# Gated cross-attention blocks on one core: VectorE's router sums and LayerNorm roots put in other places, GpSimd's split of the second block's weights moved to the end of its loop

## The chip, the core and the metric

One NeuronCore of a Trainium2 chip runs the whole program. It has TensorE (PE in the profile, its weight loads PEld), VectorE (DVE), ScalarE (ACT), GpSimd (POOL) and SyncE (SP, which here only issues DMAs). Each engine works through its own instructions in program order and waits on semaphores for the others. The metric is the device time of one execution in microseconds (us); lower is better.

## The reference, cut to what matters

```python
x = x + tanh(g_xattn[0]) * L0_xattn(layernorm(x), ctx, ...)   # 16 heads, softmax, output projection
x = x + tanh(g_ffn[0])   * L0_ffn(layernorm(x), Wg, Wu, Wd, Wr, temperature)
x = x + tanh(g_xattn[1]) * L1_xattn(layernorm(x), ctx, mask, ...)   # one head
x = x + tanh(g_ffn[1])   * L1_ffn(layernorm(x), wg, w1, w2)   # top-1 switch, 8 experts

def L0_ffn(x, Wg, Wu, Wd, Wr, temperature):       # 8 experts, all of them on every token
    weights = routing_weights(x, Wr, temperature) # sigmoid, zone test, two best, normalised
    h = silu(x @ Wg[e]) * (x @ Wu[e])             # for each expert e
    return sum_e weights[:, e] * (h @ Wd[e])
```

x is 16 sequences of 128 tokens and 256 columns, all in float32.

## The kernel before

Every float32 product is made of three matmuls on a rounded (high) part and a rest (low) part, so each activation and each weight has to be split: a copy to the rounded type, then a subtraction.

The first block runs as 17 **steps**, b = 0 to 16. In step b the attention scores of sequence b are made in two units (u = 2b and 2b+1, 8 heads each), and the output of sequence b-1 is projected, added to x (`add_residual`) and normalised (`norm1`, which ends with the write at L1035). Each group of four sequences, once through, is the input of eight experts. From step 4 on, a step also runs two experts: n = `fa` = 2(b-4)-1 and n = `fb` = 2(b-4). Expert n has halves m = 0, 1. `gate_up(n, m)` on PE makes a gate product (bank GA) and then an up product (bank UP), six matmuls of 512 columns each; ACT applies silu to the first, DVE multiplies by the second (`h_mult`, L1154), ACT rounds the product (`h_high`), and the rest is made by `h_low` on DVE (L1163) or, for experts 8 to 24, on GpSimd (L2320). PE may not overwrite UP before `h_mult` has read it. `down(n, half)` follows, and DVE adds the weighted result to x (`accumulate`, L1174).

The order of work is written out by hand for each engine. The parts that the change touches:

- **Routing.** Step b = 4, 8, 12, 16 is the last of a group: its router logits are made there. In step b+1 (5, 9, 13; `chosen` in the code) DVE turns them into expert weights by three chains of tiny operations on 128x32 numbers: `zones` (nine, L1226 to L1231), `two_best` (seven, L1191 to L1236), `expert_weights`. After step 16 the same stands in straight code.
- **Input norm of a pair of sequences, ahead of its use.** `norm_at(b)` names the pair h that is normalised in step b: pair 4 in step 4, 5 in step 7, 6 in step 8, 7 in step 11. It consists of moments on DVE (`moments0`), the reciprocal root, and `normalise0` on DVE. In the steps listed in `ROOTS` (8 and 11) the root is made by GpSimd (`root0(b)`, 16 operations on 128x1); in steps 4 and 7 by DVE (`root0()`, 11 operations on 128x2, L263 to L268). GpSimd signals `rooted`.
- **GpSimd's queue.** In each step it makes two diagonal matrices for the score shift (`diagonals`, L2277), splits the weights of the experts to come while n < 8 (`gate_up_split(n)`, `down_split(n)`: casts L2285 and subtractions L2288; PE's `gate_up(n, 0)` waits for all of `gate_up_split(n)`), masks keys (`k_masks`, L2269), adds a bias to x (`x_with_bias`, L2347) and makes the rests of the hidden rows (`h_low`).
- **Weights of the second block.** `second_weights_split` (L2354 cast, L2356 subtraction, 128x1536) stands in step 14. After the loop GpSimd makes `ctx_low(0)` (L2421) and the value bias (L2434). PE's first product of the second block, `k1_project(0)`, stands behind `gate_up(25, 0)` and waits for both the split and `ctx_low(0)`:

```python
            gate_up(25, 0)
            k1_project(0)
            gate_up(25, 1)
            xa_transpose(0)
            down(24, 0)
```

Of the kernel before, what the change touches and what calls it, by code (L numbers as in the profile page):

```python
# [8 lines left out]
ALU = mybir.AluOpType  # L9
# [8 lines left out]
B, S, D = 16, 128, 256  # L18
# [3 lines left out]
GB = 4  # L22
# [78 lines left out]
def block_kernel(nc, x, ctxT, maskf, mask0, gx, gf, wa0, bcols, bv0, bo0, w0, wrs, temp, wa1, bv1,  # L101
                 w1, w2, const, out, slots, kept):
    with ExitStack() as ctx:
# [280 lines left out]
        def norm_at(b):  # L384

            if routed_at(b) is not None:
                h = b // 2 + 2
            elif b % 2 and routed_at(b - 1) is None:
                h = (b + 1) // 2 + 1
            else:  # L390
                h = NH
            return h if h < NH else 0

        ROOTS = [b for b in range(2 * GB, STEPS) if norm_at(b)]

        def runs(n):
            return 0 <= n < NF
# [591 lines left out]
        def _(dve):  # L989
# [64 lines left out]
            def root0():  # L1054
                reciprocal_root(dve, step, mv[:, 0:2, 1:2].rearrange("p n o -> p (n o)"), rstd[:, 0:2], newton[:, 0:2])
# [263 lines left out]
            for b in range(GB, STEPS):  # L1319
# [12 lines left out]
                    stats_a(1, GB)  # L1332
                if b == GB:
                    small_ready()
                if chosen is not None:
                    zones(chosen)
                if runs(fa):
                    h_mult(fa, 0)
                if b <= B:
                    o_low(b - 1)  # L1340
                if norm_at(b):
                    if b in ROOTS:
                        moments0_for_gpsimd(norm_at(b))
                    else:
                        moments0(norm_at(b))
                if chosen is not None:
                    two_best(chosen)
                elif runs(fa - 1):
                    accumulate(fa - 1, 0)
                if runs(fa):  # L1350
                    h_low(fa, 0)
                    h_mult(fa, 1)
                if b <= B:
                    add_residual(b - 1)
                if runs(fa):
# [9 lines left out]
                    maximum(2 * b + 2)  # L1365
                if group is not None or b % 2 and b <= B:
                    x1_low(b - 1)
                if norm_at(b) and b not in ROOTS:
                    root0()
                if b == B - 1:  # L1370
                    for g in range(2):
                        moments_a(g, GB * g)
# [3 lines left out]
                if b <= B and group is None and b % 2 == 0:  # L1376
                    x1_low(b - 1)
                if norm_at(b):
                    if b in ROOTS:
                        dve.wait_ge(rooted, ROOTS.index(b) + 1)  # L1380
                    normalise0(norm_at(b))
                if chosen is not None:
                    accumulate(fa - 1, 1)
# [872 lines left out]
        def _(pool):  # L2256
# [80 lines left out]
            def root0(b):  # L2337

                n = ROOTS.index(b)
                pool.wait_ge(mom, 2 * n + 2)  # L2340
                pool.wait_ge(ln0, 2 * norm_at(b))
                root_of_both()
                pool.sem_inc(rooted, 1)

            def x_with_bias(b):
                pool.wait_ge(ln0, b + 1)
                pool.tensor_tensor(x_all[:, b, 0:D], x_all[:, b, 0:D], bo0r, ALU.add).then_inc(xb_ok, 1)  # L2347

            def second_weights_split():
                pool.wait_ge(s_wa1, 16)  # L2350
                pool.wait_ge(pj_k, 2 * NH)
                pool.wait_ge(pj_v, NH)
                pool.wait_ge(pj_q, 2 * NH)
                pool.tensor_copy(wa[0][:, 0:3, :, :], wa1_raw).then_inc(s_wa1_hi, 1)  # L2354
                pool.wait_ge(s_wa1_hi, 1)
                pool.tensor_tensor(wa[1][:, 0:3, :, :], wa1_raw, wa[0][:, 0:3, :, :], ALU.subtract).then_inc(s_wa1_lo, 1)  # L2356

            ctx0_low(0)
            pool.wait_ge(s_const, 16)
# [6 lines left out]
            for b in range(STEPS):  # L2366
                fa, fb = experts_of(b)
                nxt = (b + 1) // 2 + 1
                if b < B:
                    diagonals(2 * b + 1)  # L2370
                if 0 <= fa < E:
                    down_split(fa)
                if b % 2 and nxt < NH:
                    ctx0_low(nxt)
                if 0 < fb < E:
                    gate_up_split(fb)
                if b > GB:
                    h_low(fa, 0)
                if b in ROOTS:
                    root0(b)  # L2380
                if 0 < b < B:
                    x_with_bias(b)
                if b > GB:
                    h_low(fa, 1)
                if b + 1 < B:
                    diagonals(2 * b + 2)
                if b == B - 2:
                    second_weights_split()
                if b > GB:
                    h_low(fb, 0)  # L2390
                if b == 0:
                    pool.wait_ge(s_bo, 1)
                    x_with_bias(b)
                if b == 1:
                    router_ready()
                if b == 2:
                    pool.wait_ge(s_bo, 3)
                    pool.dma_start(slots[0:T, :].rearrange("(t p) c -> p t c", p=P),
                                   fill[:, :].rearrange("p (o c) -> p o c", o=1).to_broadcast([P, T // P, ROW])
                                   ).then_inc(s_disp, 16)  # L2400
                if 0 < fb < E:
                    down_split(fb)
                if b % 2 and nxt < NH:
                    k_masks(nxt)
                if b > GB:
                    h_low(fb, 1)
                if b == GB - 1:
                    gate_up_split(0)
                    down_split(0)
                elif 0 < fb + 1 < E:  # L2410
                    gate_up_split(fb + 1)

            def split_w1(g, i):
# [108 lines left out]
```

## Time and profile before

| | before |
|---|---|
| median of 3 runs | 703.35 us (700.91 to 706.11) |
| the profiled execution itself | 703.35 us |
| its span, first to last instruction | 701.6 us |
| PE busy | 629.4 us (90%) |
| PE weight loads busy | 534.2 us (76%) |
| DVE busy | 470.3 us (67%) |
| ACT busy | 385.7 us (55%) |
| POOL busy | 305.6 us (44%) |
| mean granted TensorE clock | 0.969 of full speed |
| chain that ended last | PE 62%, DVE 25%, issue 7%, ACT 4% |

Busy time is the sum over an engine's instructions; the chain is followed back from the last instruction to what released each one. On PE, step 4 begins near 80 us, step 7 near 166 us, step 8 near 197 us and step 13 near 333 us; the straight code behind step 16 begins near 432 us.

### The profile page before, as it was taken

The page shows a single profiled execution, that of the slowest core. Times are in us where ns is not written, and L with a number is a line of the kernel's source. Part 1 is how long each engine was busy: PE and PEld are TensorE (multiplying, and loading weights), DVE is VectorE, ACT ScalarE, POOL GpSimd, SP SyncE. Part 2 cuts the span into 40 slices and gives each one's busy share as a digit, 9 for nine tenths or more (in the row PEclk, how much of TensorE's full clock was granted, in tenths as well). Part 3 has the DMA queues.
Part 4 walks back from the last instruction along what each step waited for, and adds up shares of the span by engine and source line. Part 5 has one row for each costly group of instructions (what it writes and reads, how often), then busy time and mean ns, then how long its engine had stood idle before and what let it go on. Part 6 is the DMA issues. An engine that isn't in the chain of part 4 may idle for free.

```text
span 701.6 us, 12831 instructions
## 1 busy us (share of the span) xinstructions
PE 629.4 (90%) x4574; PEld 534.2 (76%) x4574; DVE 470.3 (67%) x1220; ACT 385.7 (55%) x610; POOL 305.6 (44%) x336
## 2 busy tenths in 40 slices
PE   4768688899798999999999889899988989999995
PEld 4546467788687788887788777889877764999995
DVE  6996988777966956656956654648557784555552
ACT  4333356577566767776757525444465432665751
POOL 3463846669683353743246224011041422454642
PEclk9988979999989999999999999999999999999998
DMA  7501232443634233423434343334222173945600
GB/s 195 183 16 66 74 135 84 166 171 137 240 150 146 95 121 133 139 91 122 165 121 161 140 151 135 121 126 161 91 93 104 44 266 117 311 172 182 222 16 29
DMA packets 43480, 94.54 MB, mean 135 GB/s; under 512 B 3535, under 2 KB 24399, under 8 KB 42400
## 3 DMA queue, kind: packets, MB, share of 16 engines
q1 hardware_dynamic: 41360, 87.64, 36.5%
q0 software_dynamic: 2064, 6.16, 2.5%
q8 instruction: 33, 0.54, 0.3%
q14 instruction: 23, 0.19, 0.1%
HBM read 72.96 MB, written 21.04 MB: 134 GB/s over the span
## 4 chain that ended last, share of the span: by engine, by line
PE 62%; DVE 25%; issue 7%; ACT 4%; DMA 1%; ACTq 0%; POOL 0%; SPq 0%; DVEq 0%; POOLq 0%
PE psum L1679 40%; PE psum L2236 7%; PE psum L1795 2%; PE psum L2163 2%; PE psum L1765 2%; DVE x_all L1174 2%; DVE work L1154 2%; PE psum L1759 2%; DVE work L1138 1%; DVE work L1035 1%; PE psum L1742 1%; DVE work L1139 1%; DVE arena L1163 1%; PE psum L1802 1%; PE psum L1719 1%
## 5 line engine op out<-in xcount | busy, mean ns | idle before, releaser
L1679 PE MATMUL psum<-arena 128*128 128x256 f32 (+1 forms) x2544 | 438.6, 330 | 24.3 <-DVE x_all L1174 7.0
L1679 PEld LDWEIGHTS psum<-arena 128*128 128x128 f32 x2544 | 375.7, 194 | 69.8 <-issue 8.2
L2277 POOL TENSOR_TENSOR diag<-neg_ident,work 128x1024 fp32r<-128x1024 f32 x32 | 60.9, 1904 | 106.7 <-DVE work L1101 99.6
L1154 DVE TENSOR_TENSOR work<-work,psum 128x512 f32<-128x512 f32 x64 | 43.8, 685 | 68.8 <-PE psum L1679 48.6
L2320 POOL TENSOR_TENSOR arena<-work,arena 128x512 fp32r<-128x512 f32 x34 | 43.8, 1289 | 91.5 <-ACT arena L669 91.5
L669 ACT ACTIVATE arena<-work 128x512 fp32r<-128x512 f32 x64 | 40.3, 630 | 64.4 <-DVE work L1154 57.0
L1174 DVE SCALAR_TENSOR_TENSOR x_all<-psum,w_exp,x_all 128x256 f32<-128x256 f32 x128 | 55.8, 477 | 28.5 <-PE psum L1679 27.9
L662 ACT ACTIVATE work<-psum 128x512 f32<-128x512 f32 x64 | 38.1, 595 | 36.5 <-PE psum L1679 35.9
L2236 PE MATMUL psum<-arena 128*128 128x256 f32 x384 | 47.9, 284 | 0.0
L623 ACT ACTIVATE work<-psum 128x1024 f32<-128x1024 f32 x32 | 32.9, 1027 | 26.5 <-PE psum L1765 22.2
L2236 PEld LDWEIGHTS psum<-arena 128*128 128x128 f32 x384 | 46.5, 191 | 0.0
L1101 DVE TENSOR_REDUCE work<-psum 128x8 f32<-128x1024 f32 x32 | 38.9, 1216 | 7.8 <-PE psum L1742 7.7
L627 ACT ACTIVATE psum<-hide 128x1024 f32<-128x1024 bf16 x42 | 42.5, 1014 | 0.0
L959 ACT ACTIVATE arena<-psum 128x256 fp32r<-128x256 f32 x64 | 22.2, 388 | 36.4 <-PE psum L1679 36.4
L1632 DVE SCALAR_TENSOR_TENSOR arena<-psum,arena 128x256 fp32r<-128x256 f32 x64 | 25.2, 420 | 20.9 <-ACT arena L959 20.7
L2288 POOL TENSOR_TENSOR arena<-work,arena 128x256 fp32r<-128x256 f32 (+1 forms) x64 | 39.0, 642 | 0.0
L2434 POOL TENSOR_TENSOR x_all<-x_all,biasr 128x256 f32<-128x256 f32 x16 | 11.2, 735 | 62.0 <-ACT work L687 62.0
L2417 POOL TENSOR_TENSOR arena<-work,arena 128x2048 fp32r<-128x2048 f32 x7 | 32.6, 4653 | 11.5 <-ACT arena L806 11.5
L2459 POOL DMA_INDIRECT out<-work,out_idx x16 | 15.9, 992 | 48.0 <-DVE work L1648 45.9
L1759 PE MATMUL psum<-arena 32*128 32x256 f32 x384 | 32.5, 302 | 2.5 <-DVE arena L1094 2.5
L662 ACT ACT_TABLE_LOAD x26 | 33.4, 1283 | 0.5
L806 ACT ACTIVATE arena<-work 128x2048 fp32r<-128x2048 f32 x16 | 30.4, 1903 | 0.0
(211 smaller groups left out, 884.6 us busy)
## 6 DMA issues: line engine op xcount, KB each, us to landing
arena<-kept SPq DMA_DIRECT2D x24, 1024.0 KB, 5.6
work<-in_w SPq DMA_DIRECT2D x16, 1024.0 KB, 7.6
kept<-arena SPq DMA_DIRECT2D x8, 1536.0 KB, 6.0
arena<-kept SPq DMA_DIRECT2D x24, 512.0 KB, 4.9
work<-in_w SPq DMA_DIRECT2D x8, 768.0 KB, 8.2
slots<-fill POOLq DMA_DIRECT2D x1, 2080.0 KB
work<-in_ctxT SPq DMA_DIRECT2D x8, 256.0 KB, 3.0
work<-in_ctxT SPq DMA_DIRECT2D x4, 512.0 KB, 5.6
```

What stands on the lines that cost most here:

```text
L627: act.activation(ps[:, bank:bank + 2, :].rearrange("p j (h q) -> p (j h) q", q=P), hide[:, m:m + 1, :].to_broadcast([P, 8, P]), ACT.Copy). ...
L662: act.activation(gu[i % 2], ps[:, GA, :], ACT.Silu).then_inc(sl, 1)
L669: act.activation(hT[n % 2][0][:, m, :], gu[i % 2], ACT.Copy).then_inc(hh, 1)
L1101: dve.tensor_reduce(mx[u % 2], ps[:, MX:MX + 2, :].rearrange("p j (h k) -> p (j h) k", k=P), AX.X, ALU.max).then_inc(mx_ok, 1)
L1154: dve.tensor_tensor(gu[i % 2], gu[i % 2], ps[:, UP, :], ALU.mult).then_inc(hm, 1)
L1174: ins = dve.scalar_tensor_tensor(x_all[:, g * GB + t, 0:D], ps[:, DN, j * D:(j + 1) * D], w_exp[g % 2][:, t, e:e + 1], x_all[:, g * GB + t ...
L1679: mm = pe.matmul(dst, left(i, k), right(j, k), start=(n == 0), stop=(n == 3 * K2 - 1))
L1759: pe.matmul(ps[:, ST + j, m * 256:(m + 1) * 256], kT[h % 2][i][r:r + 32, m, t:t + P], qM[h % 2][jj][r:r + 32, m, :, t:t + P], start=False, ...
L2236: mm = pe.matmul(ps[:, bank, j * D:(j + 1) * D], h4[i][a][:, f, j * P:(j + 1) * P], w4[i][b][:, 1, f * D:(f + 1) * D], start=(f == 0 and n ...
L2277: pool.tensor_tensor(diag, neg_ident[:, :].rearrange("p (o q) -> p o q", o=1).to_broadcast([P, 8, P]), mx[u % 2].rearrange("p (h o) -> p h ...
L2288: pool.tensor_tensor(w2s[i][1][:, c:c + step], raw[i][:, c:c + step], w2s[i][0][:, c:c + step], ALU.subtract).then_inc(low, 1)
L2320: pool.tensor_tensor(hT[n % 2][1][:, m, :], gu[i % 2], hT[n % 2][0][:, m, :], ALU.subtract).then_inc(hl, 1)
```

## The change

It has four edits, all in the order of instructions.

1. `ROOTS` now begins with step 4: the roots of steps 4 and 7 go from DVE (11 operations each) to GpSimd (16 each). In GpSimd's queue `root0(b)` stands ahead of `x_with_bias(b)` and `diagonals(2b+2)`. DVE waits for `rooted` ahead of `normalise0`. GpSimd's own wait on `ln0` is now that the norm of the previous entry of `ROOTS` has been used.
2. In steps 5, 9 and 13 `zones` goes behind `h_mult(fa, 0)` and `o_low`.
3. In the same steps `two_best` goes behind `h_mult(fa, 1)`.
4. `second_weights_split` goes from step 14 to behind the last step, ahead of `ctx_low(0)`; what it waits for stays.

```diff
-        ROOTS = [b for b in range(2 * GB, STEPS) if norm_at(b)]
+        ROOTS = [b for b in range(GB, STEPS) if norm_at(b)]
...
-                if chosen is not None:
-                    zones(chosen)
                 if runs(fa):
                     h_mult(fa, 0)
                 if b <= B:
                     o_low(b - 1)
                 if norm_at(b):
-                    if b in ROOTS:
-                        moments0_for_gpsimd(norm_at(b))
-                    else:
-                        moments0(norm_at(b))
+                    moments0_for_gpsimd(norm_at(b))
                 if chosen is not None:
-                    two_best(chosen)
+                    zones(chosen)
                 elif runs(fa - 1):
                     accumulate(fa - 1, 0)
                 if runs(fa):
                     h_low(fa, 0)
                     h_mult(fa, 1)
+                if chosen is not None:
+                    two_best(chosen)
                 if b <= B:
                     add_residual(b - 1)
...
-                if norm_at(b) and b not in ROOTS:
-                    root0()
...
                 if norm_at(b):
-                    if b in ROOTS:
-                        dve.wait_ge(rooted, ROOTS.index(b) + 1)
+                    dve.wait_ge(rooted, ROOTS.index(b) + 1)
                     normalise0(norm_at(b))
...
                 pool.wait_ge(mom, 2 * n + 2)
-                pool.wait_ge(ln0, 2 * norm_at(b))
+                if n:
+                    pool.wait_ge(ln0, 2 * norm_at(ROOTS[n - 1]) + 2)
                 root_of_both()
...
-                if b == B - 2:
-                    second_weights_split()
...
+            pool.wait_ge(s_wa1, 16)
+            pool.wait_ge(pj_k, 2 * NH)
+            pool.wait_ge(pj_v, NH)
+            pool.wait_ge(pj_q, 2 * NH)
+            pool.tensor_copy(wa[0][:, 0:3, :, :], wa1_raw).then_inc(s_wa1_hi, 1)
+            pool.wait_ge(s_wa1_hi, 1)
+            pool.tensor_tensor(wa[1][:, 0:3, :, :], wa1_raw, wa[0][:, 0:3, :, :], ALU.subtract).then_inc(s_wa1_lo, 1)
```

DVE's queue in step 13, as a difference (L1107 and L1110 are `o_normalise`, L1154 `h_mult`, L1116 `o_low`, L1226 to L1231 `zones`, L1191 to L1236 `two_best`, L1126 `add_residual`):

```order
 L1107 RECIPROCAL work<-psum 128x16
 L1110 TENSOR_TENSOR work<-psum,work 128x256
+L1154 TENSOR_TENSOR work<-work,psum 128x512
+L1116 TENSOR_TENSOR arena<-psum,arena 128x256
 L1226 TENSOR_TENSOR work<-work 128x32
...
 L1231 SCALAR_TENSOR_TENSOR work<-work 128x32
 L1154 TENSOR_TENSOR work<-work,psum 128x512
-L1116 TENSOR_TENSOR arena<-psum,arena 128x256
 L1191 TENSOR_REDUCE work<-work 128x4
...
 L1236 TENSOR_TENSOR work<-work 128x32
-L1154 TENSOR_TENSOR work<-work,psum 128x512
 L1126 SCALAR_TENSOR_TENSOR x_all<-psum,tgate,x_all 128x256
```

Both multiplications have moved up: the first is now ahead of `zones`, the second between `zones` and `two_best`. Steps 5 and 9 read alike, but for the `h_low` that DVE makes in step 5.

GpSimd's queue in step 7, before (the end of `gate_up_split(6)`, `x_with_bias(7)`, `diagonals(16)`, `down_split(6)`, `k_masks(5)`, `gate_up_split(7)`):

```order
L2288 TENSOR_TENSOR arena<-work,arena 128x256 x4
L2347 TENSOR_TENSOR x_all<-x_all,biasr 128x256
L2277 TENSOR_TENSOR diag<-neg_ident,work 128x1024
L2285 CAST arena<-work 128x128 x4
L2288 TENSOR_TENSOR arena<-work,arena 128x128 x4
L2269 TENSOR_TENSOR arena<-arena,parity 128x512 x2
L2285 CAST arena<-work 128x256 x4
L2288 TENSOR_TENSOR arena<-work,arena 128x256 x4
```

and now (the changed kernel's own line numbers, five or six lower):

```order
L2282 TENSOR_TENSOR arena<-work,arena 128x256 x4
L2324 TENSOR_SCALAR work<-work 128x1 x2
L2325 TENSOR_SCALAR work<-work 128x1 x2
L2328 TENSOR_SCALAR rscratch<-work 128x1 x2
...
L2329 TENSOR_SCALAR work<-rscratch,work 128x1 x2
L2342 TENSOR_TENSOR x_all<-x_all,biasr 128x256
L2271 TENSOR_TENSOR diag<-neg_ident,work 128x1024
L2279 CAST arena<-work 128x128 x4
L2282 TENSOR_TENSOR arena<-work,arena 128x128 x4
L2263 TENSOR_TENSOR arena<-arena,parity 128x512 x2
L2279 CAST arena<-work 128x256 x4
L2282 TENSOR_TENSOR arena<-work,arena 128x256 x4
```

The 16 operations of the root (four of the eight pairs are shown) stand ahead of everything that GpSimd still has to do for step 7 and of the split for expert 7.

GpSimd's queue at the end of the loop, before (seven `h_low`, `ctx_low(0)`, the value bias; the two split operations stand further up, in step 14):

```order
L2277 TENSOR_TENSOR diag<-neg_ident,work 128x1024
L2354 CAST arena<-work 128x1536
L2356 TENSOR_TENSOR arena<-work,arena 128x1536
L2320 TENSOR_TENSOR arena<-work,arena 128x512 x2
...
L2320 TENSOR_TENSOR arena<-work,arena 128x512 x7
L2421 TENSOR_TENSOR arena<-work,arena 128x1024
L2434 TENSOR_TENSOR x_all<-x_all,biasr 128x256 x8
```

and now:

```order
L2271 TENSOR_TENSOR diag<-neg_ident,work 128x1024
L2314 TENSOR_TENSOR arena<-work,arena 128x512
L2342 TENSOR_TENSOR x_all<-x_all,biasr 128x256
L2314 TENSOR_TENSOR arena<-work,arena 128x512 x7
L2401 CAST arena<-work 128x1536
L2403 TENSOR_TENSOR arena<-work,arena 128x1536
L2412 TENSOR_TENSOR arena<-work,arena 128x1024
L2425 TENSOR_TENSOR x_all<-x_all,biasr 128x256 x8
```

The cast and the subtraction now stand between the last `h_low` and `ctx_low(0)`. ACT's and PE's queues are unchanged.

## Rows read from the trace of the kernel before

**Rows 1.** Timeline of PE, steps 7 and 8: start, duration, operation, [idle before, releaser].

```profile
189.78 1.81 PE L1679 MATMUL psum<-arena 128*128 128x512 f32 x6 [2.25 <-DVE work L1154]
193.03 1.11 PE L1701 MATMUL psum<-cst,work 128*128 128x128 f32 x4 [1.43 <-DVE arena L1075]
...
196.63 1.70 PE L1795 MATMUL psum<-work 128*32 128x128 f32 x32
...
200.10 3.00 PE L1679 MATMUL psum<-arena 128*128 128x512 f32 x12
```

**Rows 2.** Timeline of DVE, step 7.

```profile
184.27 1.75 DVE L263 TENSOR_SCALAR work<-work 128x2 f32<-128x2 f32 x1
...
189.04 0.69 DVE L1154 TENSOR_TENSOR work<-work,psum 128x512 f32<-128x512 f32 x1
```

**Rows 3.** Timeline of POOL, steps 7, 8 and 11.

```profile
175.91 3.73 POOL L2288 TENSOR_TENSOR arena<-work,arena 128x256 fp32r<-128x256 f32 x4
...
184.10 1.90 POOL L2277 TENSOR_TENSOR diag<-neg_ident,work 128x1024 fp32r<-128x1024 f32 x1 [3.76 <-DVE work L1101]
...
191.78 2.04 POOL L2269 TENSOR_TENSOR arena<-arena,parity 128x512 fp32r<-128x512 f32 x2 [3.18 <-ACT arena L601]
...
195.15 3.24 POOL L2288 TENSOR_TENSOR arena<-work,arena 128x256 fp32r<-128x256 f32 x4
...
205.35 0.46 POOL L2330 TENSOR_SCALAR work<-work 128x1 f32<-128x1 f32 x2 [0.72 <-DVE work L1052]
...
211.61 0.72 POOL L2347 TENSOR_TENSOR x_all<-x_all,biasr 128x256 f32<-128x256 f32 x1 [0.18 <-POOL work L2335]
...
289.00 0.47 POOL L2330 TENSOR_SCALAR work<-work 128x1 f32<-128x1 f32 x2
...
294.34 0.74 POOL L2347 TENSOR_TENSOR x_all<-x_all,biasr 128x256 f32<-128x256 f32 x1 [0.18 <-POOL work L2335]
```

**Rows 4.** Timeline of DVE, step 13.

```profile
337.14 0.42 DVE L1110 TENSOR_TENSOR work<-psum,work 128x256 f32<-128x256 f32 x1
337.49 1.07 DVE L1226 TENSOR_TENSOR work<-work 128x32 f32<-128x32 f32 x1
...
340.36 0.69 DVE L1154 TENSOR_TENSOR work<-work,psum 128x512 f32<-128x512 f32 x1
```

**Rows 5.** Timeline of PE, step 13.

```profile
336.57 3.01 PE L1679 MATMUL psum<-arena 128*128 128x512 f32 x12
...
350.42 1.68 PE L1679 MATMUL psum<-arena 128*128 128x256 f32 x12 [0.26 <-DVE x_all L1174]
```

**Rows 6.** Timeline of DVE, the zone sums in step 9 and after step 16.

```profile
232.59 0.97 DVE L1228 TENSOR_SCALAR work<-work 128x4 f32<-128x4 f32 x1
...
439.63 0.18 DVE L1226 TENSOR_TENSOR work<-work 128x32 f32<-128x32 f32 x1
```

**Rows 7.** Timeline of POOL, step 14 and behind the last step.

```profile
377.91 1.47 POOL L2354 CAST arena<-work 128x1536 fp32r<-128x1536 f32 x1
379.46 3.50 POOL L2356 TENSOR_TENSOR arena<-work,arena 128x1536 fp32r<-128x1536 f32 x1
...
432.88 2.38 POOL L2421 TENSOR_TENSOR arena<-work,arena 128x1024 fp32r<-128x1024 f32 x1
```

**Rows 8.** Timeline of PE, behind the last step.

```profile
435.37 2.96 PE L1679 MATMUL psum<-arena 128*128 128x512 f32 x12 [0.54 <-issue]
439.05 3.02 PE L1679 MATMUL psum<-arena 128*128 128x512 f32 x12 [0.71 <-ACT work L662]
```

**Rows 9.** Timeline of PE, at the end of step 3.

```profile
78.90 1.08 PE L1701 MATMUL psum<-cst,work 128*128 128x128 f32 x4 [3.15 <-DVE work L1035]
```

**Rows 10.** Windows: stretch, its us, busy of PE, PEld, DVE, ACT, POOL, clock, DMA.

```profile
78.50:81.90 3.40, 3.00 (x37) 2.22 (x38) 3.02 (x12) 0.60 (x1) 3.40 (x7) 0.50 0.02 5
...
191.20:197.90 6.70, 5.27 (x42) 4.57 (x44) 4.54 (x8) 3.39 (x7) 6.12 (x10) 0.50 0.66 241
...
372.00:396.00 24.00, 24.00 (x194) 20.69 (x191) 15.73 (x40) 16.75 (x22) 14.90 (x10) 1.00 0.50 178
```

More of the change, by code:

```diff
@@ L2347, in x_with_bias @@
                 pool.tensor_tensor(x_all[:, b, 0:D], x_all[:, b, 0:D], bo0r, ALU.add).then_inc(xb_ok, 1)
[L2349 to L2356, printed above, removed]
             ctx0_low(0)
```

## The prediction

> **What bounds the kernel now.** I began with the chain that ended last: 62% of it lies on PE and 25% on DVE, so the question at each edited place is whether PE waits there, and for whom. The timeline of PE gives this as the idle time in brackets. Then I followed the queue of the engine it waits for, and at last the granted clock, as PE's waits here have a second price. Four places matter.
>
> Step 7: PE stands idle for 2.25 us ahead of an up product and for 1.43 us ahead of the transposes of pair 5 [rows 1]. DVE is the cause: its root runs from 184.27 to 189.04, and only then comes the `h_mult(6, 0)` for which PE waits [rows 2]. GpSimd has time of its own in that step, 3.76 and 3.18 us [rows 3].
>
> Steps 5, 9 and 13: DVE is the chain there. In step 13 it goes from `o_normalise` straight into `zones` at 337.49 and into `h_mult(17, 0)` at 340.36 [rows 4], and runs without a break until `accumulate(16, 0)`, for which PE waits 0.26 us at 350.42 [rows 5].
>
> Step 14: PE is busy for 24.00 of 24.00 us around the split of the weights [rows 10].
>
> Behind the last step: `ctx_low(0)` on GpSimd ends at 432.88 + 2.38 = 435.26, and `k1_project(0)` on PE starts at 435.37 after 0.54 us idle [rows 7, 8]. The view calls the wait "issue", but the 0.1 us between the two says that GpSimd released it.
>
> **The change part by part.** The profiled execution took 703.35 us, which is also the median, so the sum is made on 703.35.
>
> Root of step 4: it leaves DVE, but PE has no wait there that ends on it; cover is PE's own unbroken run of products after the wait for the last norm. GpSimd was idle then too. Nothing, from -0.5 to +0.5 us.
>
> Root of step 7: GpSimd ends `gate_up_split(6)` at 175.91 + 3.73 = 179.64. A root takes it 211.61 - 205.35 = 6.26 us or 294.34 - 289.00 = 5.34 us [rows 3]; I take 5.4, near the shorter, and keep the longer for the range. So the root ends at 185.0, and `h_mult(6, 0)`, which no longer stands behind it on DVE, comes at about 184.3. PE's gate product had ended at 189.78 - 2.25 = 187.53, so both of its waits go. At full clock PE would then need 1.5 us for the up product (half of the 3.0 us that twelve take) and half of 196.63 - 193.03 = 3.6 us for what follows, as that ran at half clock [rows 1, 10]: `values(7)` at 190.8. From there to `gate_up(7, 0)` it took 3.47 us, of which 1.3 at half clock, so some 2.85: PE is ready for expert 7 at 193.7, 6.4 us earlier.
>
> But `gate_up(7, 0)` waits for GpSimd's split, and the root now stands ahead of it. `x_with_bias` ends at 185.7, the diagonal at 187.6; `down_split(6)` took 191.78 - 3.18 - 186.00 = 2.6 us, so 190.2; the masks and `gate_up_split(7)` took 195.15 + 3.24 - 191.78 = 6.6 us, so 196.8 (197.7 with the longer root) [rows 3]. PE started expert 7 at 200.10 before. The gain is therefore 3.3 to 2.4 us, I take -3.0, and PE gets a new wait of 196.8 - 193.7 = 3.1 us, for GpSimd instead of DVE. If GpSimd kept up, it would be -6.4; these are the ends.
>
> `zones` behind `h_mult(fa, 0)`: in step 13 the up product ends at 336.57 + 3.01 = 339.58 [rows 5], so `h_mult` comes 0.8 us earlier. But DVE is free at 337.56, and has nothing before it: it now idles for 2.0 us, which `zones` used to fill. The first operation of `zones` took 1.07 us there and 0.18 us where GpSimd was not at work [rows 4, 6]; that 0.9 us falls into the idle time now. So DVE ends its chain 1.1 us later. On top, GpSimd's `h_low` for experts 9 and 17 starts just after `h_mult` and `h_high`, thus during `zones` and `two_best`, and can hold these up by as much as 1.2 us. I take +1.5 for step 13 (0.9 to 2.4). In step 9 the idle is the same, but a second held operation (0.97 against about 0.18 [rows 6]) also falls away: +0.9 (0.3 to 1.5). Step 5 is like 13, with GpSimd busy before and after: +1.0 (0.3 to 1.5). PE waited for the end of this chain before (0.26 us in step 13), so all of it reaches PE, 3.4 us in total. That PE starts the second up product earlier buys nothing: it only waits later.
>
> The Trainium skill's SBUF — State Buffer, Who interferes with whom, says that a DVE instruction with two SBUF inputs and a GpSimd instruction that reads SBUF hold a shared port for the whole instruction, and the later one waits. The 1.07 against 0.18 us fit it. Its Perfetto Trace Analysis, Optimizing Scalar/DVE Operations, adds that moving work between these two engines might therefore not help; that is rival F.
>
> Split taken out of step 14: 1.47 and 3.50 us leave GpSimd's queue [rows 7]. PE had no idle there [rows 10]: nothing, 0 to -0.3 us. The rests that were queued behind it come earlier, and nobody waits for them.
>
> Split put behind the last step: from 377.91 to the end of the subtraction at 382.96 it took 5.05 us. It now stands between the last `h_low`, which ends at 432.9, and `ctx_low(0)`, so this ends at 440.3 and `k1_project(0)` starts at 440.4 and not at 435.37 [rows 7, 8]. Queued behind it on PE are `gate_up(25, 1)`, the transposes and all of the second block. Of the 5.0 us the 0.71 us that PE waited for silu at 439.05 are absorbed: +4.3 (4.0 to 5.0). DVE's zone distance, which ACT needs for that silu, is held up by GpSimd as well, but has until 443.4.
>
> Clock: PE's clock was granted at half for 3.4 us after an idle of 3.15 us, and for 6.7 us after the idles of step 7 [rows 9, 10]. Two of the new idles are of that size: 3.1 us in step 8 and 440.4 - 434.8 = 5.6 us behind the last step. Half clock for 3.4 us costs 1.7 us where PE is dense, as it is behind both: +3.4 (0 to +6.8). The half clock that step 7 already pays is in its term above.
>
> The Trainium skill's TensorE: Matmul & The Clock Gate, What's actually happening, states that the throttled state is the default and activity releases it; the rows agree.
>
> The sum: 0 - 3.0 + 3.4 + 0 + 4.3 + 3.4 = +8.1, so 711.4 us.
>
> **The rivals.**
>
> A. The clock stays full behind both new idles. For it: two cases in the rows are few to go by. Against it: the new idles are as long as the longest of these or longer. 711.4 - 3.4 = 708.0.
>
> B. More half clock: the idle in steps 5 and 13 gathers in one place ahead of the late DVE operations and drops the clock there, and the long idle at the end costs double. Three more times 1.7: 716.5.
>
> C. The reorder of `zones` pays, which puts the result on the other side. Its mechanism: PE gets `h_mult` 0.8 us earlier in each of three steps (-2.4), and DVE's chain ends no later since `zones` runs free of GpSimd. It decides at 0.26 us: if DVE ends later by more than that, PE waits. With -3.0 in step 7, +4.3 at the end and no half clock in step 8 or at the end: 703.35 - 1.1 = 702.2.
>
> D. GpSimd keeps up in step 7, since its root runs in its idle time, and `gate_up(7, 0)` starts when PE is ready: -6.4 in place of -3.0, and no idle in step 8 (-1.7). Against it: 6.6 us of masks and splits stand between `k_high` and that product. 706.3.
>
> E. `k1_project(0)` is not held by GpSimd, that is the change does not do there what its order says: the "issue" is something else. 711.4 - 4.3 - 1.7 = 705.4.
>
> F. The moved root gains nothing. Its sixteen operations and DVE's take turns in step 7 as `zones` and the diagonal do in step 13 (1.07 for 0.18 us), and stretch the root and the splits behind it by 3 us, until `gate_up_split(7)` ends at 199.8. For it: the root of step 8 took 0.9 us longer than that of step 11 [rows 3]. Against it: that is 0.9 and not 3. 711.4 + 3.0 = 714.4.
>
> **How the numbers follow.** The forecast has 0.40, with its own range of 709 to 714; A 0.18, B 0.12, C, D and E 0.08 each, F 0.06. The range must leave out no more than 2 in 10: 704 to 717 leaves out most of C and the upper part of B. About 1% (7 us) is what a measurement of this kernel can tell from no change; the bounds are 696.3 and 710.4. Slower by more than that are about four fifths of the forecast, B, F and a little of A: 0.51. Faster by more than it is only the far end of C: 0.04. The rest is 0.45.
>
> **What would show it.** In the changed kernel's profile: no wait of PE for DVE L1154 in step 7, and in its place a wait of about 3 us ahead of `gate_up(7, 0)`, with GpSimd's last split of expert 7 ending just before it. DVE idle for 2 us ahead of `h_mult(fa, 0)` in steps 5, 9 and 13, and PE's waits for L1174 there longer by 1 to 1.5 us. No change around step 14. PE idle for some 5.5 us ahead of `k1_project(0)`. Half clock behind that and in step 8. What would make it wrong: GpSimd's queue longer or shorter than its rows of before add up to, as its operations stretch and shrink with what DVE does; and the clock.

## The result

| | before | changed |
|---|---|---|
| median | 702.79 us (700.91 to 706.11, 4 runs) | 721.62 us (718.70 to 723.15, 4 runs) |
| profiled execution, its span | 703.35, 701.6 us | 720.77, 719.0 us |
| PE busy | 629.4 us | 636.8 us |
| mean granted clock | 0.969 | 0.958 |

The ratio is 1.0251, 95% interval 1.0212 to 1.0289: about 18 us slower. That lies above the range of 704 to 717, on the side that the forecast had named.

**Steps 7 and 8.** The timeline of PE in the changed kernel (start, duration, operation, [idle before, releaser]) answers [rows 1]:

```profile
192.78 0.66 PE L1695 MATMUL psum<-cst,work 128*128 128x128 f32 x4 [1.70 <-DVE arena L1075]
...
194.94 1.08 PE L1789 MATMUL psum<-work 128*32 128x128 f32 x32
...
200.13 4.24 PE L1673 MATMUL psum<-arena 128*128 128x512 f32 x12 [2.09 <-POOL arena L2282]
```

The wait for L1154 is gone, `values(7)` comes 1.7 us earlier, and `gate_up(7, 0)` waits for GpSimd. POOL's timeline there, the root and the last split of expert 7, answers [rows 3]:

```profile
182.27 0.47 POOL L2324 TENSOR_SCALAR work<-work 128x1 f32<-128x1 f32 x2
...
187.73 0.75 POOL L2342 TENSOR_TENSOR x_all<-x_all,biasr 128x256 f32<-128x256 f32 x1 [0.18 <-POOL work L2329]
...
197.30 2.78 POOL L2282 TENSOR_TENSOR arena<-work,arena 128x256 fp32r<-128x256 f32 x4
```

The start at 200.13 equals that of before, but the changed kernel had come into step 6 2.5 us late. So the step gained 2.5 us. PE's waiting did not fall by it: it was 3.8 us in step 7 before (2.25 and 1.43 in [rows 1], the rest small), and is 1.8 us in the step and 2.09 us ahead of `gate_up(7, 0)` now. The gain is clock. The stretch from 191.2 to 197.9 that ran at half clock before [rows 10] runs at full clock now; the 32 products of `values(7)`, for one, take 1.08 us and not 1.70. But half clock follows the new wait: the product at 200.13 took 4.24 us and not 3.00.

**Step 13.** DVE's timeline answers [rows 4]. `h_mult(17, 0)` waits, and `zones` and `two_best` come behind it:

```profile
343.24 0.43 DVE L1110 TENSOR_TENSOR work<-psum,work 128x256 f32<-128x256 f32 x1
345.79 0.69 DVE L1154 TENSOR_TENSOR work<-work,psum 128x512 f32<-128x512 f32 x1 [2.12 <-PE psum L1673]
...
348.60 0.67 DVE L1193 TENSOR_TENSOR work<-work,cst 128x32 f32<-128x32 f32 x1
...
351.47 1.27 DVE L1195 TENSOR_TENSOR work<-work 128x32 f32<-128x32 f32 x1
...
353.23 0.48 DVE L1126 SCALAR_TENSOR_TENSOR x_all<-psum,tgate,x_all 128x256 f32<-128x256 f32 x1
```

PE's timeline in the same step answers [rows 5]:

```profile
356.95 0.44 PE L1814 MATMUL psum<-cst,work 128*128 128x128 f32 x2 [1.56 <-DVE work L1035]
358.97 2.93 PE L1673 MATMUL psum<-arena 128*128 128x256 f32 x12 [1.58 <-DVE x_all L1174]
362.96 5.24 PE L1673 MATMUL psum<-arena 128*128 128x256 f32 x31 [1.06 <-DVE x_all L1174]
```

Where PE had waited 0.26 us it now waits 1.56 + 1.58. The reorder also took waits away. These rows of PE in the kernel before, of steps 5, 9 and 13, are ones that the prediction did not count:

```profile
117.08 2.37 PE L1679 MATMUL psum<-arena 128*128 128x512 f32 x12 [0.30 <-DVE work L1154]
...
235.68 2.36 PE L1679 MATMUL psum<-arena 128*128 128x512 f32 x12 [0.71 <-DVE work L1154]
...
344.12 0.38 PE L1742 MATMUL psum<-arena 32*128 32x256 f32 x2 [0.65 <-ACT psum L627]
```

The first two are gone, and the third, which stands in all three steps, is 0.16 us. All waits counted, PE's idle time in steps 5, 9 and 13 was 3.5, 1.6 and 2.2 us before and is 5.2, 3.3 and 4.4 us now: 5.7 us more.

**Behind the last step.** POOL and then PE answer [rows 7, 8]:

```profile
445.60 1.47 POOL L2401 CAST arena<-work 128x1536 fp32r<-128x1536 f32 x1
447.15 3.42 POOL L2403 TENSOR_TENSOR arena<-work,arena 128x1536 fp32r<-128x1536 f32 x1
450.52 2.34 POOL L2412 TENSOR_TENSOR arena<-work,arena 128x1024 fp32r<-128x1024 f32 x1
```

```profile
452.97 5.38 PE L1673 MATMUL psum<-arena 128*128 128x512 f32 x13 [5.42 <-POOL arena L2412]
```

The idle of 0.54 us became 5.42 us, and the releaser that had been "issue" is named: GpSimd.

**The clock.** Windows of the changed kernel, from step 5 to 700 us, in which PE's clock was granted at half, 1.2 and not 2.4 GHz (columns as in [rows 10]; up to step 4 both kernels have the same ones):

```profile
129.90:136.80 6.90, 5.97 (x28) 5.98 (x29) 3.80 (x7) 1.99 (x4) 4.51 (x9) 0.51 0.00 1
201.60:205.00 3.40, 3.40 (x11) 2.69 (x10) 0.52 (x1) 0.76 (x2) 2.95 (x9) 0.50 0.65 257
215.30:218.70 3.40, 3.40 (x14) 3.30 (x15) 1.31 (x2) 3.37 (x3) 1.90 (x1) 0.50 0.21 77
249.40:252.80 3.40, 2.98 (x14) 2.99 (x15) 2.44 (x5) 0.00 (x0) 1.83 (x1) 0.50 0.00 0
358.60:362.00 3.40, 2.93 (x12) 2.64 (x12) 2.43 (x5) 0.00 (x1) 1.87 (x1) 0.50 0.00 0
413.20:416.70 3.50, 3.45 (x10) 2.87 (x11) 1.20 (x3) 1.12 (x2) 1.28 (x1) 0.51 0.00 0
433.70:437.10 3.40, 3.40 (x13) 2.91 (x12) 0.00 (x0) 1.97 (x5) 0.00 (x0) 0.50 0.05 16
450.80:457.60 6.80, 4.63 (x11) 3.69 (x12) 4.99 (x12) 3.44 (x6) 4.82 (x5) 0.50 0.13 39
```

A clock of 0.958 over 719.0 us is (1 - 0.958) x 2 x 719.0 = 60 us at half; before it was 43 us. Two of these windows lie behind waits that the change did not touch. The first of them in the changed kernel, at step 15:

```profile
413.25 4.62 PE L1673 MATMUL psum<-arena 128*128 128x512 f32 x18 [2.00 <-DVE work L1154]
```

In the kernel before, PE had a wait of 1.99 us at the same place, and the window behind it has the full clock:

```profile
403.60:407.10 3.50, 3.48 (x34) 3.08 (x38) 1.79 (x4) 1.75 (x3) 1.57 (x2) 1.00 0.13 16
```

Both traces hold the same 4574 matmuls, so the start of the n-th one can be set against the other. In each stretch the difference has two parts: PE stood idle for longer, or the same products took longer, which is the clock.

| stretch | PE idle, us | same products, us |
|---|---|---|
| steps 5, 9 and 13 | +5.7 | +3.7 |
| steps 7 and 8 | +0.1 | +0.5 |
| steps 15 and 16 | 0.0 | +3.1 |
| behind the last step | +4.1 | +1.9 |
| near 550 us | +0.6 | -1.8 |
| the rest | -0.7 | 0.0 |
| sum | +9.8 | +7.4 |

Near 550 us the kernel before has 3.4 us at half clock that the changed one does not. The two sums and 0.2 us ahead of the first product are the 17.4 us between the spans. The 7.4 us is also the difference of PE's busy time in the table above. It is somewhat less than half of the 17 us that were added at half clock, as not all of that time is filled with products.

### The profile page after: what moved, and what is told of

Its sections match the earlier page's. It is cut to its first block, busy times and chain, and to the rows that moved or that the text cites. A ratio compares the mean times of both kernels' runs of the same rounds, so it can differ in the third digit from the quotient of the medians.

```text
span 719.0 us, 12846 instructions
## 1 busy us (share of the span) xinstructions
PE 636.8 (89%) x4574; PEld 542.0 (75%) x4574; DVE 465.7 (65%) x1198; ACT 385.7 (54%) x610; POOL 315.2 (44%) x368
## 4 chain that ended last, share of the span: by engine, by line
PE 62%; DVE 22%; issue 6%; POOL 5%; ACT 3%; DMA 0%; ACTq 0%; DVEq 0%; SPq 0%; POOLq 0%
PE psum L1673 42%; PE psum L2230 6%; PE psum L2157 2%; PE psum L1789 2%; PE psum L1759 2%; PE psum L1753 1%; DVE work L1035 1%; DVE work L1138 1%; DVE x_all L1174 1%; DVE work L1154 1%; PE psum L1736 1%; POOL arena L2282 1%; DVE work L1139 1%; PE psum L1796 1%; POOL arena L2279 1%
## 5 line engine op out<-in xcount | busy, mean ns | idle before, releaser
L1673 PE MATMUL psum<-arena 128*128 128x256 f32 (+1 forms) x2544 | 446.8, 334 | 31.1 <-DVE x_all L1174 9.5
L1673 PEld LDWEIGHTS psum<-arena 128*128 128x128 f32 x2544 | 384.2, 198 | 76.4 <-issue 13.6
L1154 DVE TENSOR_TENSOR work<-work,psum 128x512 f32<-128x512 f32 x64 | 43.9, 686 | 90.9 <-PE psum L1673 73.1
L2230 PEld LDWEIGHTS psum<-arena 128*128 128x128 f32 x384 | 46.5, 191 | 0.0
```

What stands on the lines that cost most here:

```text
L1154: dve.tensor_tensor(gu[i % 2], gu[i % 2], ps[:, UP, :], ALU.mult).then_inc(hm, 1)
L1673: mm = pe.matmul(dst, left(i, k), right(j, k), start=(n == 0), stop=(n == 3 * K2 - 1))
L2230: mm = pe.matmul(ps[:, bank, j * D:(j + 1) * D], h4[i][a][:, f, j * P:(j + 1) * P], w4[i][b][:, 1, f * D:(f + 1) * D], start=(f == 0 and n ...
```

## The experiments

All are edits of the kernel before, where nothing else is said. Ratios are against the kernel before, run beside them, with 95% intervals.

**The roots alone.**

```diff
-        ROOTS = [b for b in range(2 * GB, STEPS) if norm_at(b)]
+        ROOTS = [b for b in range(GB, STEPS) if norm_at(b)]
```

(and the changed wait for `ln0` on GpSimd.)

> The kernel before, with the roots of steps 4 and 7 moved to GpSimd and nothing else changed. Theory (waits and clock): the wait for DVE L1154 in step 7 goes, expert 7 starts 2.5 us earlier as in the changed kernel, with a wait of about 2 us for GpSimd in its place. If that wait and its followers bring half clock as in the changed kernel (1.2 + 1.5 us) the result is 703.35 - 2.5 + 2.7, near 703.5; if the half clock there came from the other edits, 701. Rival (a clock that depends on the whole run): half clock appears in steps 15 and 16 too, +3 us, 706.

Measured: 704.86 us, ratio 1.0002 (0.9966 to 1.0038). The first reading held. Expert 7 started 2.5 us earlier relative to the steps ahead of it, and half clock behind the new wait and behind the wait of step 8 gave 2.6 us back. PE's waiting in steps 7 and 8 together is that of before within 0.2 us. Nothing showed in steps 15 and 16. The profile also holds something new, in step 6. The same DVE operation in the kernel before, and then here:

```profile
148.45 0.70 DVE L1163 TENSOR_TENSOR arena<-work,arena 128x512 fp32r<-128x512 f32 x1
```

```profile
148.45 4.34 DVE L1163 TENSOR_TENSOR arena<-work,arena 128x512 fp32r<-128x512 f32 x1
```

It started at the same time and took 3.6 us longer, and the products behind it came 2.0 us later. More on it at the end.

**zones and two_best alone**, moved as in the change.

```diff
-                if chosen is not None:
-                    zones(chosen)
                 if runs(fa):
                     h_mult(fa, 0)
...
                 if chosen is not None:
-                    two_best(chosen)
+                    zones(chosen)
...
                     h_mult(fa, 1)
+                if chosen is not None:
+                    two_best(chosen)
```

> The kernel before, with zones behind h_mult(fa, 0) and two_best behind h_mult(fa, 1), and nothing else changed. Theory: PE waits 1.8 + 1.7 + 2.5 = 5.9 us longer in steps 5, 9 and 13, and half clock of 0.7 + 1.3 + 1.1 us follows these waits: 703.35 + 9.0 = 712, and with the half clock of steps 15 and 16 too (3.1 us), if this reorder is what brings it, 715.5. Rival (only the waits count): 709. Rival C of the prediction (the reorder is no loss): 703.

Measured: 715.02 us, ratio 1.0171 (1.0119 to 1.0223), at 12 us the largest part of the change. PE's idle time in the three steps is 13.0 us against 7.2, and half clock fell behind steps 5, 9, 13 and the untouched waits of 15 and 16, as expected of the larger of the two sums.

**The split alone**, behind the last step.

```diff
-                if b == B - 2:
-                    second_weights_split()
...
+            second_weights_split()
```

> The kernel before, with the split of the second block's weights behind the last step of GpSimd's queue and nothing else changed. Theory: PE's wait ahead of k1_project(0) goes from 0.54 to about 5.4 us, +4.9, less 0.9 absorbed at the silu, plus 2.2 of half clock behind it, less 1.3 if the half clock near 550 us goes as in the changed kernel: 703.35 + 4.9 = 708.3. Rival (the split out of step 14 gives something back in steps 14 to 16): 705 or less.

Measured: 710.94 us, ratio 1.0113 (1.0068 to 1.0159), above the 708.3 expected; the profiled execution was the fastest, 707.58 us, so that its profile shows the smaller end. PE's row:

```profile
440.08 7.33 PE L1679 MATMUL psum<-arena 128*128 128x512 f32 x24 [5.41 <-POOL arena L2420]
```

435.37 became 440.08, +4.7, and up to that product nothing differs by as much as 0.5 us: taking the split out of step 14 gave nothing.

**The changed kernel with PE kept busy.**

```diff
+            def keep_clock(bank, n, cols):
+                for _ in range(n):
+                    pe.matmul(ps[:, bank, 0:cols], ident_b[:, :], ..., start=True, stop=True, ...)
...
+                keep_clock(GA, warm, 2 * P)     # in gate_up(fb, 0): 26, 14, 14 in steps 5, 9, 13
...
+            keep_clock(0, 24, 4 * P)
             k1_project(0)
```

> The changed kernel, with PE kept busy by products whose result is not used: 26, 14 and 14 of 256 columns ahead of the second gate product in steps 5, 9 and 13, and 24 of 512 columns ahead of k1_project(0). All waits of the changed kernel stay as they are. Theory (the clock costs several us beyond the waits): the half clock behind these four places goes, 0.7 + 1.3 + 1.1 + 2.2 = 5.3 us, and perhaps that of steps 15 and 16 with it: 716, down to 713. Rival (waits alone explain it, the clock is hidden): no change, 721. If the added products themselves delay PE, they show as a later start of the second gate product: above 721.

Measured: 719.53 us, ratio 1.0239 (1.0170 to 1.0309): 1 to 2 us below the changed kernel, which the interval does not separate from nothing. In the profile the half clock at 129.9, 249.4 and 450.8 is gone, and PE gained 2.6, 1.3 and 1.9 us there, where 0.7, 1.3 and 2.2 were expected. In step 13 it is not gone: 6.8 us of half clock stand at 358.0, where the changed kernel has 3.4, and PE lost 1.3 us. Another 6.8 us stand at 429.7 and 3.4 us at 566.2, and in step 6 one L1163 took 4.33 us. Over its 4 executions the mean time at half clock is 55 us, against 63 us of the changed kernel, and little came of these 8 us. As a proof by total time it is inconclusive.

**zones alone**, `two_best` right behind it and ahead of `h_mult(fa, 1)`.

```diff
                 if chosen is not None:
+                    zones(chosen)
                     two_best(chosen)
```

> The kernel before, with zones behind h_mult(fa, 0), directly ahead of two_best, which stays where it was. Theory (what costs is the idle time of about 2.1 us that zones used to fill, at the head of DVE's chain): PE's waits for L1035 and L1174 in steps 5, 9 and 13 grow by 1.7 to 2.5 us each as with both moved, and the time is that of both moved, 712 to 715. Rival (two_best behind h_mult(fa, 1) is what makes the chain late): near the kernel before, 704.

Measured: 710.79 us, ratio 1.0083 (1.0052 to 1.0114), 6 us over the kernel before: the reorder of `zones` costs, but less than the 712 to 715 expected. PE's idle time grew by 1.9, 0.6 and 1.1 us in steps 5, 9 and 13, and only step 5 reached the 1.7 to 2.5 us of the theory.

**two_best alone**, behind `h_mult(fa, 1)`, with `zones` in its old place.

```diff
-                if chosen is not None:
-                    two_best(chosen)
-                elif runs(fa - 1):
+                if chosen is None and runs(fa - 1):
                     accumulate(fa - 1, 0)
                 if runs(fa):
                     h_low(fa, 0)
                     h_mult(fa, 1)
+                if chosen is not None:
+                    two_best(chosen)
```

> The kernel before, with two_best behind h_mult(fa, 1) and zones ahead of h_mult(fa, 0) as before. Theory: DVE does the same work up to the norm with no new idle time ahead of it, so PE's waits for L1035 and L1174 stay within 0.5 us: 703 to 705. Rival: a wait for the second product's own end puts idle time into DVE's chain here as well, 1 us in each of three steps and a clock drop or two behind it: 708 to 710.

Measured: 711.98 us, ratio 1.0126 (1.0089 to 1.0164). Here my theory fell: `two_best` costs by itself, as the rival said, and more than its 708 to 710. PE's idle time grew by 0.7, 1.6 and 1.4 us in the three steps. The profiled execution was the fastest of four, 706.79 us, so it shows the smaller end. DVE's timeline of step 13 in that kernel shows how:

```profile
340.77 0.69 DVE L1154 TENSOR_TENSOR work<-work,psum 128x512 f32<-128x512 f32 x1
341.37 0.42 DVE L1116 TENSOR_TENSOR arena<-psum,arena 128x256 fp32r<-128x256 f32 x1
343.58 0.69 DVE L1154 TENSOR_TENSOR work<-work,psum 128x512 f32<-128x512 f32 x1 [1.79 <-ACT work L662]
...
345.31 1.17 DVE L1235 TENSOR_TENSOR work<-work 128x32 f32<-128x32 f32 x1
...
346.73 0.48 DVE L1126 SCALAR_TENSOR_TENSOR x_all<-psum,tgate,x_all 128x256 f32<-128x256 f32 x1
```

The chain as a whole is best read from `o_normalise` (L1110) to the residual (L1126) of step 13. "Held" is what the small operations of `zones` and `two_best` took above their 0.19 us; gaps under 0.1 us are not counted as idle.

| kernel | L1110 to L1126 | DVE idle in it | held by GpSimd | PE idle, steps 5 + 9 + 13 |
|---|---|---|---|---|
| before | 7.5 us | 0 | 2.1 us | 7.2 us |
| zones alone | 8.9 | 2.1 | 1.3 | 11.0 |
| two_best alone | 9.2 | 1.8 | 1.9 | 10.9 |
| both (the change) | 10.0 | 2.1 | 2.4 | 12.9 |

DVE was busy without a break in this chain before: operations taken from ahead of a product that isn't ready leave idle time of their own length, up to the wait. With `zones` alone the chain is 1.4 us longer: 2.1 us of idle time, less 0.9 us since the first operation is no longer held by the diagonal. Moving both makes it 1.1 us longer still, although the idle time is the same, since both `h_low` of GpSimd now run beside 128x32 operations: the second one holds L1195 for 1.1 us. With `two_best` ahead of `h_mult(fa, 1)` the second `h_low` runs beside the 128x1 operations of the norm, and these are not held. In the total, moving both (10 to 12 us by its two measurements) is clear of `zones` alone (6 us), but not of `two_best` alone (9 us).

**The roots, with PE kept busy** ahead of `gate_up(7, 0)`: 16 unused products of 256 columns.

```diff
+                if n == GB + 3 and m == 0:
+                    pe.wait_ge(sl, i)
+                    keep_clock(GA, 16, 2 * P)
```

> The kernel before, with the roots moved to GpSimd, and 16 products of 256 columns whose result is not used on PE in the wait ahead of gate_up(7, 0). Theory (the moved root gains 2.5 us of waiting, and half clock behind the new wait takes it back): the half clock behind gate_up(7, 0) goes, 1.1 us, and perhaps that of step 8 too, 1.5 us: 700.5 to 702. Rival (GpSimd's own queue is the bound until well into step 8, so the clock there is hidden): 703.5, as without them.

Measured: 704.58 us, ratio 0.9990 (0.9968 to 1.0012). In its profile no half clock stands in step 8, and the two places cost 2.6 us less than with the roots alone, as expected. The total shows about 0.8 us, which does not separate the two readings; the profiled execution lost 6.8 us of half clock at 143.2 and a held L1163 of 5.42 us at 138.66.

**The split, with PE kept busy** ahead of `k1_project(0)`.

> The kernel before, with the split of the weights behind the last step, and 24 products of 512 columns whose result is not used on PE ahead of k1_project(0). GpSimd ends at the same time. Theory: half clock of 6.8 us behind k1_project(0) goes, 2 to 3 us less than without them, 707 to 708 by the median where without them it was 710.9. Rival (the clock there costs nothing): 711.

Measured: 711.06 us, ratio 1.0103 (1.0075 to 1.0131), against 1.0113 without. So the total is that of the rival. The half clock behind `k1_project(0)` is gone, and by the end of the silu wait behind it PE had gained 1.6 us against the split alone, where 2 to 3 were expected. A gain of 1.6 us, 0.2%, lies inside both intervals, and the profiled execution lost it again in half clock at 214.6 and 405.7.

**The roots, and the masks behind the split.** In step 7 GpSimd makes `k_masks` (2.04 us) ahead of `gate_up_split(7)`, though nobody needs the masks for two steps.

```diff
-                if b % 2 and nxt < NH:
-                    k_masks(nxt)
                 if b > GB:
                     h_low(fb, 1)
...
                 elif 0 < fb + 1 < E:
                     gate_up_split(fb + 1)
+                if b % 2 and nxt < NH:
+                    k_masks(nxt)
```

> The kernel before, with the roots moved to GpSimd, and in each odd step k_masks behind gate_up_split in GpSimd's queue (they are needed two steps later). Theory (in step 7 GpSimd's queue has become PE's bound, and the idle time there brings half clock): gate_up_split(7) ends 2.0 us earlier, PE's wait of 2.09 us ahead of expert 7 goes, and the half clock of 1.1 + 1.5 us behind it too: 4.5 us less than before at the start of expert 7 and up to 2.6 more behind it, 697 to 700. Rival (the next wait of DVE's chain in step 8, 1.58 us for L1035, takes up what expert 7 gains): 702 to 703.

Measured: 701.74 us against 703.64, ratio 0.9958 (0.9930 to 0.9985): between the theory's 697 to 700 and the rival's 702 to 703, and 0.4% faster than the kernel before. Against the roots alone (1.0002) the two intervals do not quite separate it, so that the masks' part rests on the profile. PE's row of `gate_up(7, 0)` has no wait and the full clock:

```profile
197.96 3.02 PE L1679 MATMUL psum<-arena 128*128 128x512 f32 x12
```

Against the kernel before, PE was 2.4 us late ahead of step 7 (a held L1163 of 4.99 us and 3.4 us of half clock, both in step 6) and 2.1 us early at `gate_up(7, 0)`: 4.5 us gained, of which 2.1 us are waiting and the rest clock. It stayed so to the end.

**The masks alone.**

> The kernel before, with k_masks behind gate_up_split in GpSimd's queue and nothing else changed. PE waits 3.00 us for GpSimd ahead of gate_up(7, 0). Theory: expert 7 starts 2.0 us earlier, 701.5. Rival (GpSimd's queue is hidden there): 703.5.

Measured: 707.35 us, ratio 1.0048 (1.0017 to 1.0078). The expectation misread a row: the 3.00 us at `gate_up(7, 0)` [rows 1] are the duration of the product, and PE had no idle time ahead of it. So there was nothing to gain. The loss has no single place that I can prove: the profiled execution has a held L1163 of 4.99 us in step 6, waits of 2.19 and 1.98 us in step 7, and half clock at 218.6, 409.8 and 430.2. The last two stand behind the waits of steps 15 and 16, as in the changed kernel, though here no edit touches steps 5, 9 or 13.

**zones and two_best once more.**

> The kernel with zones and two_best moved, once more and in more rounds, for the share of the clock. Waits alone would give 6 us (1.8 + 1.7 + 2.5), ratio 1.0085. Theory (half clock adds as much again): 12 us, ratio 1.017, at a mean granted clock of 0.958 to 0.960 where the kernel before has 0.969. Rival: the first measurement was high by chance, ratio 1.010 or less.

Measured: 714.58 us, ratio 1.0137 (1.0110 to 1.0163), mean clock 0.961 beside 0.971 for the kernel before. That lies between the two figures: 9.6 us, where PE's idle time in the three steps grew by 5.7.

**The change without its reorder of zones**: roots and split only.

> The changed kernel with zones and two_best back in their old places, so that only the moved roots and the moved split are left. Theory (the reorder of zones is what made the forecast too low, and the edits add up): 0 for the roots and 6 to 8 us for the split, ratio 1.009 to 1.012, some 11 us less than the changed kernel, at a mean granted clock near 0.966. Rival (the edits raise each other's cost, through the clock): 1.015 or more.

Measured: 709.95 us, ratio 1.0082 (1.0043 to 1.0121), just under the expected figures. The reorder costs the changed kernel some 12 us (18 less 6), about as much as alone. The parts add up: 0 + 10 to 12 + 6 to 8 against 18.

**The clock, over all executions.** With the mean clock of each of 156 executions, taken against the mean of its own kernel, the time grows by 0.30 us for each us at half clock (correlation 0.71). Where PE is dense the profiles show 0.5. Mean time at half clock: before 40 to 45 us, roots 43, split 48, zones and two_best 56 to 59, the changed kernel 63. As an estimate, the 20 us more of the changed kernel are worth 6 us at 0.30; the two profiles, with 17 us more, show 7.4.

## Why the prediction was wrong

Taken edit by edit, with the half clock behind each, the prediction had -1.3 for the roots, +3.4 for the reorder of `zones` and `two_best`, and +6.0 for the split. The runs gave 0, 10 to 12, and 6 to 8. So the step that failed is the reorder: its waits were priced too low, and the half clock behind them at nothing.

- **Root of step 4: right.** Nothing changed there.
- **Root of step 7: right about GpSimd's queue, wrong about the waits.** Predicted were -3.0 us and a wait of 3.1 us for GpSimd; it was -2.5 us and 2.09 us. The root took 5.46 us, as assumed, and the splits ended 0.8 us later than forecast. But "both of its waits go" failed: the wait for L1154 went, the one for the transposes became 1.70 us, as `normalise0` was held by GpSimd (2.90 us for two operations that take 0.73). `values(7)` thus came at 194.94 and not at 190.8 + 2.5. With the new wait PE's idle time is what it was, and the gain is half clock that is gone. 2.6 us of half clock behind the new waits took it back, where 1.7 was forecast: net nothing.
- **The reorder: the term that was mis-sized most.** Predicted +3.4 us of waiting (1.0, 0.9 and 1.5); PE's idle time grew by 5.7 (1.7, 1.7 and 2.2), and the edit costs 10 to 12 by measurement. The 2 us of new idle time on DVE and the 0.9 us of hold that falls into it were both seen, and `zones` alone bears them out (+1.4 for the forecast's +1.1 in step 13). What was priced too low was the hold by the second `h_low`: the text names up to 1.2 us and put 0.4 into the sum, and it took 1.1. I had priced the two moves as one and never asked what `two_best` alone would do. That the earlier up product "buys nothing" was wrong too: waits of 0.30 and 0.71 us for L1154 and 0.5 us in each step for ACT went, and without that the reorder would have cost more.
- **The clock behind the reorder: put at nothing.** The forecast priced half clock only behind idle times as long as the 3.15 us of [rows 9]. In the changed kernel it also followed waits of 1.6 to 2.3 us, and the same products took 3.7 us more in steps 5, 9 and 13. Another 3.1 us stand in steps 15 and 16, behind waits that no edit touched. The kernel with the reorder alone has them in both its profiles, but so has the one with the masks alone, and so it isn't shown that the reorder brings them. Over the whole kernel the clock cost 7.4 us and not 3.4.
- **Split out of step 14: right**, nothing. **Split behind the last step: right**, +4.1 us of waiting for +4.3, `k1_project(0)` at +4.7 for +5.0. The clock behind it took 1.9 us for 1.7.
- Rival A fell: half clock stands behind both new idle times. Rival B named the mechanism for steps 5, 13 and the end; it stopped at 716.5 because it too left the waits of the reorder at 3.4 us and added only 5 us of clock.
- Rival C failed at its own point of 0.26 us: DVE's chain ended 2.5 us later in step 13. Rival D's state of step 7 (expert 7 starts when PE is ready) is what the masks behind the split made, and paid 4.5 us in that step. Rival E fell: the "issue" of 0.54 us was GpSimd. Rival F's outcome, a moved root that gains nothing, is what the roots alone measured, but not by its mechanism: GpSimd's splits ended 0.8 us late and not 3.

What stays open: why the same wait of 2.0 us is followed by half clock in one execution and not in another, and how much of the total the clock is. The three kernels with PE kept busy neither confirm nor refute the 7.4 us by their totals. Their profiles do so place by place in steps 5, 8, 9 and behind the last step, but not in step 13; the figure rests on these, on the durations of the same products, and on the mean clocks.

## What to carry to other kernels

When a chain of one engine has no idle time and another engine waits for its end, work moved behind an operation that isn't ready leaves a gap that nothing fills, even if that operation itself starts earlier. Ask also which instructions of a neighbour the moved work will now run beside. Price each new wait of PE twice, once as idle time and once as half clock behind it; here that followed many waits of 1.6 to 2.3 us, though not all. Before work is given to a less busy engine, look at what stands behind it in that engine's queue: in the profile the root paid only once the masks had left the way of the split.

## What the hardware showed

**A DVE operation can be held by more than one GpSimd instruction.** L1163 (128x512, both inputs in SBUF) takes 0.69 us. Between 138 and 150 us, in 5 of the 14 profiles, it took 4.3 to 5.4 us, while GpSimd ran its eight casts and subtractions of `gate_up_split` without a gap. In the roots-alone kernel, POOL's rows around it were:

```profile
147.34 1.42 POOL L2285 CAST arena<-work 128x256 fp32r<-128x256 f32 x4
148.73 2.82 POOL L2288 TENSOR_TENSOR arena<-work,arena 128x256 fp32r<-128x256 f32 x4
151.51 0.73 POOL L2348 TENSOR_TENSOR x_all<-x_all,biasr 128x256 f32<-128x256 f32 x1
```

It began at 148.45, and ended at 152.79, after the last of them. GpSimd's fourth cast had begun 0.08 us ahead of it. In the kernel before L1163 began at the same time and was through in 0.70 us; there that cast began 0.09 us behind it and took 0.87 us, where the others took 0.42: GpSimd was the one that waited. Which of the two happens seems to be decided by a fraction of a us, and costs PE about 2 us. With the clock it may be why executions of one kernel differ by several us. The Trainium skill's SBUF — State Buffer, Who interferes with whom, says that a DVE instruction with two SBUF inputs contends with a GpSimd instruction that reads SBUF, that the shared port pair is an exclusive lock, and that issue order decides who blocks. The trace agrees that one of the two is blocked, and goes further: the wait of 3.6 us lasted over several instructions of 0.4 to 0.7 us.

**Small operations are held too.** With the split behind the last step, an operation on 128x32 that takes 0.18 to 0.27 us in the kernel before took as long as the rest of GpSimd's subtraction:

```profile
447.52 3.08 DVE L1221 TENSOR_SCALAR work<-work 128x32 f32<-128x32 f32 x1
```

The 128x1 operations of DVE kept their length beside GpSimd: in each of the 14 profiles 60 or more of them overlap an instruction of GpSimd, and none took longer than 0.28 us.
